# The maximum pass of an attention layer: matmuls over all 128 rows in place of one half for each head

## The edit

Each matmul of the maximum pass now takes all 128 rows of `qa` and `ka`, so that rounded k also meets the low part of q; before, it took the 64 rows of its head. What is read in addition has to be there: the first run and run 7 wait for the DMA copies of k, and run 3 waits for the low part of q and no longer only for the rounded one.

```diff
@@ -308,6 +308,7 @@
         def max_pe(pe, n, w, r):
             if r == 0:
                 pe.wait_ge(s_lo0, 4 * n + 2)
+                pe.wait_ge(s_dup[1], 16 * 2 * (n + 1))
             elif r == 8:
                 pe.wait_ge(s_mx, NR * n + 7)
             elif r == 6:
@@ -315,12 +316,13 @@
             else:
                 pe.wait_ge(s_mx, NR * n + r)
                 if r == 3:
-                    pe.wait_ge(s_hi0, 4 * n + 3)
+                    pe.wait_ge(s_lo0, 4 * n + 3)
+                elif r == 7:
+                    pe.wait_ge(s_dup[3], 16 * 2 * (n + 1))
             for s, c, at in MAX_RUNS[r]:
                 for h in range(2):
-                    hp = slice(h * DH, (h + 1) * DH)
-                    mm = pe.matmul(banks[:, MAX_BANK[r] + h, at:at + width(s, c)], qa[hp, w, h, s * P:(s + 1) * P],
-                                   ka[hp, w, h, c * BLK:c * BLK + width(s, c)], start=True, stop=True)
+                    mm = pe.matmul(banks[:, MAX_BANK[r] + h, at:at + width(s, c)], qa[:, w, h, s * P:(s + 1) * P],
+                                   ka[:, w, h, c * BLK:c * BLK + width(s, c)], start=True, stop=True)
             mm.then_inc(s_kp, 1)
 
         def turn_pe(pe, n, half, first):
```

## The program it belongs to

```python
q = jnp.einsum('bse,hde->bhsd', x, Wq) + bq[None, :, None, :]
k = jnp.einsum('bse,hde->bhsd', x, Wk) + bk[None, :, None, :]
v = jnp.einsum('bse,hde->bhsd', x, Wv) + bv[None, :, None, :]
causal = jnp.triu(jnp.ones((s, s), bool), 1)
scores = jnp.einsum('bhsd,bhtd->bhst', q, k) / scale
scores = jnp.where(causal[None, None], -jnp.inf, scores)
att = jax.nn.softmax(scores, axis=-1) / scale
z = jnp.einsum('bhst,bhtd->bhsd', att, v)
```

## The kernel as it stood

| | before |
|---|---|
| median of 3 runs | 1245.74 us (1240.27 to 1247.1) |
| profiled execution | 1247.1 us, span 1245.3 us |
| TensorE (PE) busy | 1112.4 us, 89% |
| VectorE (DVE) busy | 796.8 us, 64% |
| ScalarE (ACT) busy | 698.4 us, 56% |
| GpSimd (POOL) busy | 539.4 us, 43% |
| chain that ended last | PE 58%, DVE 27%, issue 9%, ACT 3% |
| the maximum pass (L322) | 384 matmuls, 74.5 us busy, 440 ns mean |
| idle time of TensorE before L322 | 68.6 us until VectorE L541, 45.3 us issue, 17.7 us until VectorE L546 |

### Profiler output for the unedited kernel

The page is one execution under the profiler, slowest core; times in us unless marked ns, Lnnn a source line. Parts: engine busy times, 40 slices in busy tenths (PEclk is TensorE's granted clock), DMA queues, the critical chain, the costliest instruction groups (busy, mean ns, idle before and its releaser), DMA issues.

```text
span 1245.3 us, 16734 instructions
## 1 busy us (share of the span) xinstructions
PE 1112.4 (89%) x5836; PEld 591.6 (48%) x5836; DVE 796.8 (64%) x1587; ACT 698.4 (56%) x943; POOL 539.4 (43%) x445
## 2 busy tenths in 40 slices
PE   5699999999999999999964779999999949999998
PEld 2345445544454545455423532222322228878876
DVE  5677776877777877777735332223322158999998
ACT  3254554554554544554422049998999837666664
POOL 1265655655655565655640000000000015878876
PEclk9799999999999999999985579999999968999999
DMA  3111111111111111111200000000000000311210
GB/s 103 32 41 24 35 38 26 41 33 31 35 32 33 41 32 26 41 33 26 66 1 1 0 3 11 11 11 8 12 11 10 10 4 3 127 63 66 84 51 34
DMA packets 34888, 40.22 MB, mean 32 GB/s; under 512 B 19380, under 2 KB 22084, under 8 KB 33788
## 3 DMA queue, kind: packets, MB, share of 16 engines
q1 hardware_dynamic: 34812, 39.23, 12.5%
HBM read 19.23 MB, written 1.11 MB: 16 GB/s over the span
## 4 chain that ended last, share of the span: by engine, by line
PE 58%; DVE 27%; issue 9%; ACT 3%; SPq 1%; POOL 1%; DMA 1%; DVEq 0%; ACTq 0%
PE banks L903 9%; PE banks L377 7%; PE banks L891 6%; PE banks L305 5%; PE banks L362 5%; DVE qb L1208 5%; DVE mxa L541 5%; PE banks L322 4%; PE banks L363 4%; PE banks L396 3%; PE banks L343 3%; PE banks L386 2%; DVE kb L526 2%; DVE zz L576 2%; DVE qb L555 2%
## 5 line engine op out<-in xcount | busy, mean ns | idle before, releaser
L655 POOL TENSOR_TENSOR pacc<-pacc,prob 128x1024 f32<-128x1024 f32 (+3 forms) x160 | 274.0, 1712 | 70.9 <-ACT prob L467 61.4
L467 ACT ACTIVATE prob<-banks 128x1024 f32<-128x1024 f32 x192 | 155.7, 811 | 192.2 <-PE banks L363 157.0
L912 ACT ACTIVATE prob<-banks 128x1024 f32<-128x1024 f32 x256 | 238.8, 1094 | 23.7 <-PE banks L891 23.7
L1241 POOL TENSOR_TENSOR ka<-prob,qb 128x512 fp32r<-128x512 f32 x108 | 165.2, 1551 | 60.3 <-ACT qb L1191 33.8
L377 PE MATMUL banks<-prob,v 128*64 128x512 f32 (+3 forms) x768 | 166.2, 511 | 1.6 <-POOL prob L646 1.6
L362 PE MATMUL banks<-qa,ka 128*128 128x512 f32 (+3 forms) x384 | 158.1, 419 | 5.4 <-ACT prob L467 3.9
L903 PE MATMUL banks<-prob,v 128*32 128x512 f32 x1024 | 137.7, 611 | 1.0 <-DVE pacc L920 0.5
L857 POOL TENSOR_TENSOR sq<-sq 64x512 f32<-64x512 f32 x8 | 8.3, 1032 | 292.4 <-DVE sq L853 292.4
L1197 ACT ACTIVATE prob<-banks,w 128x512 f32<-128x512 f32 x144 | 94.5, 686 | 71.3 <-PE banks L1159 71.3
L646 POOL TENSOR_SCALAR_AFFINE_SELECT prob<-prob 128x256 f32<-128x256 f32 x128 | 52.1, 407 | 183.4 <-ACT prob L467 183.4
L363 PE MATMUL banks<-qb,kb 72*128 72x512 f32 (+3 forms) x384 | 130.8, 349 | 0.0
(11 more groups left out here) (193 smaller groups left out, 1671.9 us busy)
## 6 DMA issues: line engine op xcount, KB each, us to landing
qb<-qa SPq DMA_DIRECT2D x64, 128.0 KB, 2.3
ka<-ka SPq DMA_DIRECT2D x64, 128.0 KB, 2.3
prob<-gate_rows SPq DMA_DIRECT2D x8, 1024.0 KB, 4.5
w<-in_experts SPq DMA_DIRECT2D x9, 514.0 KB, 3.6
wqkv<-in_wqkv SPq DMA_DIRECT2D x16, 193.0 KB, 2.4
x<-in_x SPq DMA_DIRECT2D x4, 256.0 KB, 4.1
zz<-pacc SPq DMA_DIRECT2D x64, 16.0 KB
wpr<-pacc SPq DMA_DIRECT2D x64, 16.0 KB
```

Source lines behind the costliest of these rows:

```text
L467: act.activation(pr[:, j % NRING, :, 0:wd], banks[:, 0:2, 0:wd], ACT.Exp, scale=SCALE0).then_inc(s_exp, 1)
L655: pool.tensor_tensor(pacc[:, sbk, :, o:BLK], pacc[:, sbk, :, o:BLK], pr[:, j % NRING, :, 0:wd], ALU.add).then_inc(s_padd, 1)
L912: act.activation(prob[:, n % NP1, :], banks[:, 2 * (n % 3):2 * (n % 3) + 2, :].rearrange("p b c -> p (b c)"), ACT.Exp, scale=2 * SCALE1).t ...
L1241: pool.tensor_tensor(act2[1][:, tb % 2, i, :], hid[:, tb % 2, i, :], act2[0][:, tb % 2, i, :], ALU.subtract).then_inc(s_hlP, 1)
```

## A guess before measuring

TensorE was taken to bound the attention stage: 34 us of added matmul time, less 11 us hidden in gaps, leaves 23, plus 2 for narrow runs, giving 1271 us, between 1261 and 1284.

## Measured

The kernel now needs 1.1% more time.

The changed kernel takes 1259.17 us (median of 4 runs, 1254.09 to 1262.68) against 1243.82 us before (4 runs): the ratio is 1.0111, 95% interval 1.0085 to 1.0138. It is slower by 15.4 us; the forecast was 25 us slower, with 1261 us as the lower end of the range. The profiled execution has a span of 1258.6 us.

A forecast was written before the change was run, and what follows sets the result against it.

The forecast's parts named there:

- TensorE sets the pace of the attention stage, with short gaps: Attention stage, 200 to 300 us: TensorE busy 95.46 of 100 us; gaps of 1.48, 0.20 and 0.23 us per unit.
- Pairs ran side by side before, and the change ends that: Maximum pass: two heads' half-height matmuls took the time of one; full-height ones take that of two.
- 2.13 us more a unit, of which gaps hide 0.67, so 1.46: TensorE, maximum pass: 9 x 0.237 us more a unit, 34 us in 16; after gaps, 23 us left.
- The price of a pair, 0.237 us: Maximum pass on TensorE: each pair of 512-column matmuls takes 0.237 us more at full height.
- its rival: Maximum pass: pairs never shared the array, nothing added, 1246 us, or 1240 if switching heights cost something; same 0.05, faster 0.03.
- A long gap hides 0.24 us, and the gaps of 0.20 and 0.23 us fill: TensorE gaps ahead of scoring runs and output projection: they absorb 0.67 us a unit, 11 us in all.
- Narrow runs add 2 us: Maximum pass: runs narrower than 512 columns cost a little more than their columns, adding 2 us in all.
- The new waits cost nothing: Waits for k copies and q's low part: free, as copies were issued well before and low parts written over 1 us ahead.

The follow-up runs named there:

- run 7: Not a follow-up: a matmul group of the unit's maximum pass (numbered 0 to 9); in the changed kernel it waits for the DMA copies of k.
- run 3: Not a follow-up: a matmul group of the unit's maximum pass (numbered 0 to 9), where the VectorE reduction chain begins; in the changed kernel it waits for q's low part.
- run 5: Not a follow-up: the matmul group of the unit's maximum pass (numbered 0 to 9) behind TensorE's long gap, 1.48 us before and 1.89 after; units are measured from it.
- run 4: Not a follow-up: a matmul group of the unit's maximum pass (numbered 0 to 9), ahead of the long gap; before, it started 2.1 us ahead of its own reduction.
- run 9: Not a follow-up: the last-numbered matmul group of the unit's maximum pass (numbered 0 to 9); the changed unit's delay was 0.53 us after it.

## Afterwards

### Why the prediction was right in direction and too high

In what follows the undisturbed unit is one in which the granted clock was full all along; it is measured from run 5 to run 5. A unit is one pair of heads of one batch, 16 of them; the ten runs of its maximum pass have the numbers 0 to 9 of the diff, and run 5 is the one behind the long gap of TensorE, 1.48 us before.

**TensorE sets the pace of the attention stage, with short gaps: right but for one stretch.** With run 3 alone made full-height, the unit went from 36.93 to 37.16 us although the next TensorE group started no later. From run 3 to run 5 the path goes over VectorE, which reduces run 3, works on k and on the rows of the maximum and reduces run 4 without a gap: 5.94 us before, 6.17 after the change.

**Pairs ran side by side before, and the change ends that: right, and the main cause.** With the matmuls left at half height but both heads of a pair put on the same rows, the undisturbed unit rose from 36.92 to 38.28 us. The height and the number of the matmuls were as before; what was taken away is that the two of a pair lay on different rows (the new waits were in as well, and cost nothing by themselves). The Trainium skill, page "TensorE: Matmul & The Clock Gate", Part 3, says that small matmuls in distinct row groups run concurrently; the traces agree, with 0.43 us for a pair of 512 columns on two halves and 0.66 us on one.

**2.13 us more a unit, of which gaps hide 0.67, so 1.46: the step that failed.** The price of a pair, 0.237 us, was right by itself: with both heads on the same rows the pair of 512 columns cost 0.23 us more (0.66 against 0.43), and the unit grew by 1.36, close to 1.46. It failed as the price of this change, because full height also takes away a cost that half height had, and the sum had no term for that. Among full-height neighbours, a half-height group on the same rows started its successor 0.08 to 0.10 us later than a full-height one of as many columns, and the full-height group behind it took 0.10 to 0.11 us longer. The rows of the weight loads show where: behind a half-height pair the load of the next group starts with that group's first matmul (254.32 and 254.32), behind a full-height pair 0.23 us ahead of it, under the pair (530.87 and 531.10). For a single pair of 512 columns the two nearly cancel: from run 2 to the next product with v it is 2.41 us before and 2.44 us after. Over the unit the give-back on the path is 38.28 - 37.94 = 0.34 us. The change therefore costs 1.36 - 0.34 = 1.02 us a unit, 16 us in 16 units, where 23 were forecast. Each group taken with the group behind it, the four matmuls of runs 5 and 6 cost 0.25 us of this (1.83 against 1.58), the six of runs 7 and 8 cost 0.21 (1.90 against 1.69), run 1 costs 0.13, run 3 costs 0.23 over VectorE, and runs 0, 2 and 9 together 0.03; the last 0.17 are waits. The prediction named a cost of switching heights, but only inside its rival and not as a term of its sum. The Trainium skill, page "TensorEngine Tiling (Array Packing)", Key Properties, says that a change of the tiling mode drains TensorE; the 0.08 to 0.11 us on either side of the change of height agree with it, and so does the later weight load, but no row shows a drain as such, and whether it or the load alone makes the cost stays open.

**A long gap hides 0.24 us, and the gaps of 0.20 and 0.23 us fill: half right.** Run 4, ahead of the long gap, cost nothing. But it did not fill the gap: it starts sooner after the transpose ahead of it, 0.03 us after it (from 34.13 to 34.16 us of the unit), 0.20 before, and the group behind it is 0.10 us shorter. TensorE so reached its last group ahead of the gap 3.42 us after run 3, 3.59 before. With run 3's 0.24 us added on VectorE's side, the gap grew from 1.48 to 1.89 us. The gaps of 0.20 and 0.23 us stayed at 0.17 and 0.24, since what the groups gave back turned into waiting there; with half-height matmuls on the same rows, where nothing is given back, both were gone. Run 0, which the forecast charged to the last of them, moved nothing: the unit was 0.55 us behind at its start and 0.52 behind it, after the next group. Against the unit before, the delay was 0.22 us at run 7, 0.53 after run 9, 0.66 after run 1, 0.78 at run 3 and 1.02 at the next run 5.

**Narrow runs add 2 us: not seen as a surcharge.** Run 0 (128 and 384 columns) cost nothing, run 1 (256) 0.12 to 0.13 us, which is its columns.

**The new waits cost nothing: right.** The three waits alone made 1.0014 of the time before (0.9989 to 1.0039), with units of 36.94 us.

**The clock: no term of the sum, 2.6 us in the profiled execution.** Of 15 units 7 held a stretch at half clock before and 10 after. With 0.9 us of TensorE's work moved into the long gap, the changed kernel ran all units from 60 us on at about 37.97 us and a granted clock of 1.00, so the added work alone does not bring the drops. The kernel took 1.0081 of the time before in place of 1.0111, a gain that is not clear of noise. The half-height kernel with the same move took 1236.4 us, 12.0 us less than the 1248.42 of the full-height one. The gap alone does not set the drops either: with both heads on the same rows the gap was 1.49 us, as before, and the clock 0.93 in place of 0.98.

So the side-by-side pairs that were lost are the cause of the slower time, at +1.36 us a unit, and the switches of height that went away are why it was less than forecast. Summed up for the profiled execution: 15 x 1.02 + 2.6 = 17.9 us in the stretch of 15 units, less 4.6 us outside it, for which no cause is known, gives the 13.3 us between the two spans; the medians lie 15.4 us apart. That this is so near to 16 x 1.02 is in part luck, as the clock and the rest nearly cancel.

### What to carry to other kernels

When matmuls over part of the rows stand in small groups among full-height ones, two effects have opposite signs: those on different rows run side by side, and each group pays at its end and in its successor, here 0.20 us together, as the successor's weights are not loaded under it. It did not pay where the successor had tiles of 128*64 (run 1 ahead of the sums). Price a change of height per group (start of the group to start of the group after the next), not per matmul by its columns: a lone pair of 512 columns came out even here (2.41 and 2.44 us), four or six matmuls in a row did not (0.25 and 0.21 us more). Where a reduction chain on another engine feeds TensorE back, the run at its head counts in full even if TensorE itself has slack there; and a gap of 1.5 to 1.9 us behind such a chain is worth a trial at splitting it, since it can cost the clock as well: the split took the stretches at half clock from 7 of 15 units to 2 in the half-height kernel, at 0.9979 of its time (0.9959 to 0.9999).

### What the runs showed of the hardware that was not expected

- A pair of half-height matmuls with 512 columns: 0.43 us to the next group on two halves, 0.66 us on the same half; full height 0.57, and the fp32 group behind it 1.87 us in place of 1.98. The next group's weight load starts under a full-height pair (0.23 us ahead of its first matmul) and not under a half-height one (with its first matmul).
- The clock drops. With one gap of 1.89 us a unit, 10 of 15 units had a stretch at half clock, which made them 1.0 to 1.2 us longer; with the gap split into 0.63 and 1.04 us, none of 14 had. With half the columns and a gap of 1.87 us, 11 of 15 units were longer than 37.5 us against 36.82: less work did not help. But the gap is not all of it. The kernel with both heads on the same rows had a gap of 1.49 us, as before, and a granted clock of 0.93 in place of 0.98. What makes that one drop so much more stays open; no run here separates it.
